# A decoder layer's expert second layer as 32x32 products at sixteen array positions, with x added by an identity product

## The edit

The second layer of each (e, s) is a product of its own, with 32 rows of `inner` and of f2: row position `a` (member of the quad), column position `q` (quad of a set of four), bank `a`. Eight quads (a pair of sets) fill four banks. `y` is now two halves of 256 columns. Of the first half, VectorE and ScalarE each evict two of the four banks of a pair, in pieces of 512 elements; of the second, ScalarE evicts all, and the pairs alternate between two groups of four banks. Relu is one instruction for a quad, and `inner` isn't cleared. The experts are ordered differently in f1, f2 and bias1, and f2 comes in loads of two quads by 256 columns; where they wait and land is changed too. Transposes are eight of 64 columns rather than 32 of 16. Combining is in three column parts (256, 128, 128); in the first two an identity product puts x into the bank first and ScalarE copies the sum out, in the last VectorE adds as before. SyncE's queue stores.

```diff
-            def outer_layer(m):
-                part, q, some = OUTER[m]
...
-                for i in range(some):
-                    columns = slice(i * WIDTHS[part], (i + 1) * WIDTHS[part])
-                    mm = nc.tensor.matmul(out[:, columns], inner[:, q + i, :], f2_at(m)[:, columns],
-                                          start=True, stop=True)
-                mm.then_inc(d_full, 1)
+            def outer_layer(part, m):
+
+                j = m // 2
+                out = banks_of(part, j)
+                if m % 2 == 0:
+                    if part == 0 and j == 0:
...
+                    elif part == 0 or j == 1:
+                        pe.wait_ge(y_taken_v, 2 * (PAIRS if part else j))
+                        pe.wait_ge(y_taken_s, 2 * (PAIRS if part else j))
+                    elif j >= 2:
+                        pe.wait_ge(y_taken_s, 2 * PAIRS + 4 * (j - 1))
+                for q in range(Q):
+                    i = m * Q + q
...
+                    at = i % 2 * WIDTH
+                    for a in range(Q):
+                        mine = slice(a * F, (a + 1) * F)
+                        mm = nc.tensor.matmul(out[q * GROUPS:(q + 1) * GROUPS, a, m % 2 * WIDTH:(m % 2 + 1) * WIDTH],
+                                              inner[mine, i, a * GROUPS:(a + 1) * GROUPS],
+                                              f2_at(part, i // 2)[mine, at:at + WIDTH], start=True, stop=True)
+                if m % 2 == 1:
+                    mm.then_inc(y_full, 1)
...
-            inner_layer(0)
-            inner_layer(1)
-            for q in range(QUADS):
-                if q + 2 < QUADS:
-                    inner_layer(q + 2)
-                outer_layer(q)
-            for m in range(QUADS, len(OUTER)):
-                outer_layer(m)
...
+            for m in range(SETS):
+                for q in range(Q):
+                    inner_layer(m * Q + q)
+                if m > 0:
+                    outer_layer(0, m - 1)
+            outer_layer(0, SETS - 1)
+            for m in range(SETS):
+                outer_layer(1, m)
+
+            for v in range(OUTS):
+                part, n = divmod(v, TILES)
+                first, end, pieces, with_x = COMBINED[part]
...
+                if with_x:
+                    nc.tensor.matmul(out, ident[:], x_rows[:, n, first:end], start=True, stop=False)
                 for g in range(Q):
                     group = n * Q + g
...
+                    mm = nc.tensor.matmul(out[g * TG:(g + 1) * TG], pick[:, group * TG:(group + 1) * TG],
+                                          rows[:, group // 2, first:end, group % 2], start=not with_x, stop=True)
...
+        def evict(copy, part, j, h, e):
+
+            columns = slice(e * EVICTED, (e + 1) * EVICTED)
+            r = (2 * j + h) * Q
+            return copy(y[part][:, columns, r:r + Q].rearrange("p n (m l) -> p n m l", m=2),
+                        banks_of(part, j)[:, 2 * h:2 * h + 2, :].rearrange("p l (m n) -> p n m l", m=2)[:, columns])
...
+            for j in range(PAIRS):
+                dve.wait_ge(y_full, j + 1)
+                for e in range(2):
+                    evict(nc.vector.tensor_copy, 0, j, 0, e).then_inc(y_taken_v, 1)
+
+            dve.wait_ge(y_taken_v, 2 * PAIRS)
+            for part in range(PARTS):
+                dve.wait_ge(y_taken_s, (2 if part == 0 else 6) * PAIRS)
+                for i in range(PIECES):
+                    at = part * WIDTH + i * PIECE
                     nc.vector.transpose(rows[:, :, at:at + PIECE, :].rearrange("p h d e -> p d h e"),
...
+                                        y[part][:, i * PIECE:(i + 1) * PIECE, :]).then_inc(rows_ready, 1)
...
-            act.wait_ge(cleared, 1)
...
+            def activate(i):
+
+                u = hidden_at(i)
                 act.wait_ge(f_full, u + 1)
...
+                nc.scalar.activation(inner[:, i], ps_f[u % 3][:, 0:P], ACT.Relu, bias=bias1[:, i:i + 1]
+                                     ).then_inc(f_free[u % 3], 1)
+
+            for m in range(SETS):
+                for q in range(Q):
+                    activate(m * Q + q)
+                if m >= 3 and m % 2 == 1:
+                    j = m // 2 - 1
+                    act.wait_ge(y_full, j + 1)
+                    for e in range(2):
+                        evict(nc.scalar.copy, 0, j, 1, e).then_inc(y_taken_s, 1)
+            act.wait_ge(y_full, PAIRS)
+            for e in range(2):
+                evict(nc.scalar.copy, 0, PAIRS - 1, 1, e).then_inc(y_taken_s, 1)
+            for j in range(PAIRS):
+                act.wait_ge(y_full, PAIRS + j + 1)
+                for h in range(2):
+                    for e in range(2):
+                        evict(nc.scalar.copy, 1, j, h, e).then_inc(y_taken_s, 1)
```

More of the change, by code:

```diff
@@ L15 @@
 LOWEST = -3.0e38
-F2_HOME, F1_HOME = 25632, 121568
+SPLIT_HOME, F2_HOME, F1_HOME = 8192, 25632, 121568
 class Spaces:
@@ L821, in _ @@
             sp.wait_ge(fc_low, FC_PIECES)
-            for q in range(experts.F2_AHEAD):
-                sp.dma_start(experts.f2[:, q], w["f2"][q][:, 0:D // 2]).then_inc(f_loaded, 16)
+            for q in range(experts.F2_HOME):
+                sp.dma_start(experts.f2[:, q], w["f2"][0, q]).then_inc(f_loaded, 16)
             for q in range(experts.F1_MORE):
@@ L1133, in expert_ffn @@
     GROUPS = B * L // TG
[L1135 to L1139, removed]
-    WARM_UP = 24
[L1141 to L1152, removed]
+    PARTS, SETS = 2, QUADS // Q
+    PAIRS = SETS // 2
+    WIDTH = D // PARTS
+    FIRST, MORE = experts.F1_FIRST, experts.F1_MORE
+    LATE, LAST = FIRST + MORE, FIRST + MORE + TILES
+    HOME, F2_PAIRS = experts.F2_HOME, QUADS // 2
+    SPLIT_RING, F2_RING = 4, 13
+    WARM_UP = 24
+    PIECE = 64
+    PIECES = WIDTH // PIECE
+    EVICTED = WIDTH // 2
+    COMBINED = ((0, 256, 4, True), (256, 384, 6, True), (384, 512, 8, False))
+    OUTS = len(COMBINED) * TILES
     tokens_at = lambda b, k: (b - 1) * (C + 1) + k
@@ L1174, in expert_ffn @@
         split = sb("split", [P, SPLIT_RING, 2, D], F32R)
+        assert SPLIT_HOME == 4 * (C * ES + L + 2 * ES * Q)
         sb("before_f2", [P, F2_HOME // 4 - C * ES - L - 2 * ES * Q - SPLIT_RING * 2 * D])
-        sb("f2_home", [P, F2_RING, WIDTHS[0]])
-        f2_ring = experts.f2
+        sb("f2_home", [P, HOME, 2 * WIDTH])
         wide = sb("wide", [P, C * ES * GROUPS])
-        taken = wide[:].rearrange("p (c a q g) -> p c a q g", c=C, a=Q, q=QUADS)
+        taken = wide[:].rearrange("p (c e g) -> p c e g", c=C, e=ES)
+        by_set = wide[:].rearrange("p (c q j h m l g) -> p c q j h m l g", c=C, q=Q, j=PAIRS, h=2, m=2, l=2)
         rows = wide[:].rearrange("p (h d e) -> p h d e", d=D, e=2)
@@ L1186, in expert_ffn @@
         xnT = inner[:].rearrange("p q n -> p (q n)")[:, 0:C * L].rearrange("p (c n) -> p c n", c=C)
[L1188 to L1192, removed]
-        f1_late = experts.y[:, 0:T * C * P * 2].rearrange("p (b s c n) -> p b s c n", b=B, s=T, c=C)
@@ L1194, in expert_ffn @@
[L1194 to L1219, removed]
+        AREA = QUADS * WIDTH
+        y = [experts.y[:, at:at + AREA].rearrange("p (n r) -> p n r", r=QUADS) for at in (AREA, 0)]
@@ new lines, in expert_ffn, with f1_at @@
+        f1_late = experts.y[:, 0:T * C * P * 2].rearrange("p (b s c n) -> p b s c n", b=B, s=T, c=C)
+        f1_last = experts.f1_last
+        def f1_at(i):
+            if i < FIRST:
+                return experts.f1_first[:, i]
+            if i < LATE:
+                return experts.f1_more[:, i - FIRST]
+            if i < LAST:
+                b, s = divmod(i - LATE, T)
+                return f1_late[:, B - 1 - b, s]
+            return f1_last[:, i - LAST]
+        flat = lambda tile: tile.rearrange("p c n -> p (c n)")
@@ new lines, in expert_ffn, with f2_at @@
+        SECOND_OVER = F2_PAIRS - HOME
+        f2_turn = lambda part, pair: pair - HOME if part == 0 else SECOND_OVER + pair
+        def f2_at(part, pair):
+            if part == 0:
+                return experts.f2[:, pair] if pair < HOME else flat(f1_at(pair - HOME))
+            over = SECOND_OVER + pair
+            if over < LATE:
+                return flat(f1_at(over))
+            if pair < LATE - SECOND_OVER + HOME:
+                return experts.f2[:, pair - (LATE - SECOND_OVER)]
+            return flat(f1_last[:, pair - (LATE - SECOND_OVER + HOME)])
@@ L1220, in expert_ffn, with banks_of @@
+        lower = ctx.enter_context(nc.psum_tensor("ff_lower", [P, Q, 512], F32))
+        upper = ctx.enter_context(nc.psum_tensor("ff_upper", [P, Q, 512], F32))
+        ps_m = [lower[:, 0], lower[:, 1]]
+        ps_d = [lower[:, 2], lower[:, 3], upper[:, 0]]
+        ps_f = [upper[:, 1], upper[:, 2], upper[:, 3]]
+        def banks_of(part, j):
+            return lower if part == 0 or j % 2 == 1 else upper
+        ctrl_loaded, zeroed = sem("ctrl_l"), sem("zeroed")
```

(173 more changed lines are left out.)

38 lines of the change are left out of this document (11 added, 27 removed).

## What the kernel has to compute

```
# x: (16, 512, 512); every core has 2 sequences
x = x + self_attention(layernorm(x))
x = x + cross_attention(ctx_1024, layernorm(x))
x = x + ffn(layernorm(x))

def ffn(x):                          # 32 experts x 4 sets = 128 (e, s), 32 hidden units each
    grouped = x.reshape(B, g, 32, 512)                # groups of 32 tokens
    logits = einsum('bgtd,des->bgtes', grouped, controller) + tie
    perm = (logits == max(logits, over t))            # each (e, s) picks one token of each group
    dispatched = einsum('bgtd,bgtes->bgesd', grouped, perm)
    inner = relu(einsum('bgesd,desf->bgesf', dispatched, f1) + bias)
    intermediate = einsum('bgesf,esfd->bgesd', inner, f2)
    return einsum('bgesd,bgtes->bgtd', intermediate, perm)
```

## The kernel as it stood

| | us |
|---|---|
| time, median of 3 runs (range) | 517.05 (516.49 to 517.7) |
| span of the profiled execution, slowest core | 513.6 |
| spans of the 8 cores | 506.6 to 513.6 |
| TensorE products / weight loads busy | 448.5 / 332.9 |
| VectorE busy | 313.8 |
| ScalarE busy | 315.1 |
| GpSimd busy | 93.6 |

### Profiler output for the unedited kernel

The page is one execution under the profiler, slowest core; times in us unless marked ns, Lnnn a source line. Parts: engine busy times, 40 slices in busy tenths (PEclk is TensorE's granted clock), DMA queues, the critical chain, the costliest instruction groups (busy, mean ns, idle before and its releaser), DMA issues. The chain is left out here.

```text
span 513.6 us, 8877 instructions; the slowest of 8 cores (506.6 to 513.6 us)
## 1 busy us (share of the span) xinstructions
PE 448.5 (87%) x2968; PEld 332.9 (65%) x2968; DVE 313.8 (61%) x688; ACT 315.1 (61%) x898; POOL 93.6 (18%) x90
## 2 busy tenths in 40 slices
PE   4869999989989899998956889888799678999994
PEld 3648886647565757775344557776676455899972
DVE  3655568677767778787548424556632646344795
ACT  2424558777859677977559636664541344888750
POOL 1520200021011001001109313444310434000000
PEclk9669999999999999999986989999999979999998
DMA  8449901864475264700060825000000022489424
GB/s 195 152 98 254 199 7 44 190 171 111 111 196 148 60 158 121 160 3 0 0 202 6 215 76 165 1 1 2 2 0 1 20 83 82 102 217 225 114 72 135
DMA packets 41692, 52.63 MB, mean 102 GB/s; under 512 B 5695, under 2 KB 25279, under 8 KB 41647
## 3 DMA queue, kind: packets, MB, share of 16 engines
q1 hardware_dynamic: 39343, 49.96, 38.6%
q10 hardware_dynamic: 2304, 2.10, 1.2%
HBM read 33.17 MB, written 2.10 MB: 69 GB/s over the span
## 5 line engine op out<-in xcount | busy, mean ns | idle before, releaser
L620 ACT ACTIVATE sa_prob<-sa_prob,sa_top 128x512 f32<-128x512 f32 x128 | 92.1, 721 | 49.8 <-DVE sa_top L532 48.6
L532 DVE CUSTOM_DVE_ANT_0 sa_prob<-sa_ps_s,sa_bias 128x512 f32<-128x512 f32 x128 | 85.5, 687 | 22.2 <-PE sa_ps_s L344 12.1
L354 PEld LDWEIGHTS sa_ps_t<-shared_ident,sa_prob 128*128 128x128 f32 x512 | 59.8, 140 | 37.3 <-ACT sa_prob L620 26.8
L354 PE MATMUL sa_ps_t<-shared_ident,sa_prob 128*128 128x128 f32 x512 | 77.9, 276 | 2.6 <-ACT shared_y L470 2.5
L1083 ACT ACTIVATE ca_prob<-ca_ps_s,ca_ntop 128x120 f32<-128x120 f32 x128 | 44.4, 360 | 39.6 <-DVE ca_ntop L1009 38.5
L344 PE MATMUL sa_ps_s<-sa_stack 128*128 128x512 f32 x128 | 60.4, 474 | 1.8 <-DVE sa_top L532 1.8
L470 DVE COPY shared_y<-sa_ps_t 128x512 f32<-128x512 f32 x62 | 42.7, 689 | 17.9 <-PE sa_ps_t L354 17.6
L936 PE MATMUL ca_ps_m<-ca_fc_split,ca_oT 128*128 128x512 f32 x192 | 50.1, 419 | 1.6 <-ACT shared_y L1069 1.6
L844 POOL TENSOR_TENSOR ca_prob<-ca_prob,ca_rtotal 128x480 f32<-128x480 f32 x32 | 35.3, 1106 | 68.4 <-DVE ca_rtotal L1015 68.4
L318 PE MATMUL sa_ps_m<-early_xT_high,sa_w_parts 128*128 128x512 f32 x128 | 41.8, 409 | 5.7 <-DVE sa_split L505 4.1
L936 PEld LDWEIGHTS ca_ps_m<-ca_fc_split,ca_oT 128*128 128x128 f32 x192 | 37.8, 200 | 12.0 <-ACT shared_y L1069 1.9
(11 more groups left out here) (136 smaller groups left out, 812.8 us busy)
## 6 DMA issues: line engine op xcount, KB each, us to landing
sa_stack<-sa_split SPq DMA_DIRECT2D x128, 128.0 KB, 2.4
sa_bias<-in_skewed SPq DMA_DIRECT2D x16, 448.0 KB, 7.3
late_f<-in_f SPq DMA_DIRECT2D x48, 128.0 KB, 3.7
shared_y<-in_f SPq DMA_DIRECT2D x24, 256.0 KB, 5.0
late_f<-in_f SPq DMA_DIRECT2D x16, 256.0 KB, 6.0
ca_fc<-in_fc SPq DMA_DIRECT2D x1, 2048.0 KB, 11.0
out<-tokens ACTq DMA_DIRECT2D x16, 128.0 KB, 1.9
tokens<-in_x SPq DMA_DIRECT2D x4, 256.0 KB, 3.7
```

The source lines that it names most:

```text
L354: tr = nc.tensor.transpose(ps_t[m % 3][:, t * P:(t + 1) * P], prob[:, h % PROBS, t, j * P:(j + 1) * P], ident[:])
L532: nc.vector.tensor_tensor_reduce(prob[:, hh % PROBS, t, :], ps_s[n % 3][:], bias[:, h % BIASES, off:off + L], -1.0, -LOWEST, ALU.add, ALU.min,
L620: nc.scalar.activation(tile, tile, ACT.Exp, bias=top[:, n % (2 * T):n % (2 * T) + 1], scale=-1.0, accum_out=total[:, cc, t, a:a + 1]).then ...
```

## On the chip

The edit cost 0.51% of the run time.

The changed kernel took 519.61 us (median of 7 runs, 518.14 to 520.9) against 517.0 us (514.91 to 517.7): a ratio of 1.0051, 95% interval 1.003 to 1.0073. It is slower by about half a per cent. Measured again later the ratio was 1.0032 (1.0008 to 1.0056).

What follows compares the result with a forecast made beforehand. TensorE was taken to bound the stage after 438.3 us, then transposes and combining. Stalls +4.9, cheaper products -1.0 and the rest -0.8 gave +3.1 us, less half a microsecond: 519.6 us, 80% range 513.5 to 526 us.

Steps and rivals of the forecast that it cites:

- The bound of the stage: After 438.3 us: TensorE sets the end at 0.89 plus 0.43 us a quad, then VectorE's transposes and the combining products follow.
- The price of a quad's second layer: Expert layer, second-layer products: eight instructions of 44 to 54 ns, 0.40 us per quad, about 1 us saved over the first half.
- The stalls: First half of the columns: ScalarE evicts late when TensorE wants the banks, about 1.7 us three times, 5 us lost.
- The end of the first half: First half of the columns on TensorE: it ends near 485 us, not 481 us.
- What bounds the rest: After the first half: transposes wait for second-half evictions, x added on TensorE is off the path; 27.9 us against 28.7 us.
- The strongest way to the other side: Products at 44 ns or below, ScalarE's copies better hidden: both halves shrink 1.5 to 3 us, about 514 us; faster 0.28.
- The way to over 540 us: Second-layer products: four row positions overlap only by twos, giving over 540 us; no chance of its own, slower in all 0.62.
- the sum: Whole change: +4.9 - 1.0 - 0.8 = +3.1 us, less half a microsecond for fewer, longer transposes.
- the last eight outputs: End of the tail, outputs of 128 columns: 3 us more in words, 3.4 us in the addition to 27.9 us.

## Afterwards

### Why the predicted time was right, and the steps to it were not

The prediction was 519.6 us and the measurement 519.61 us; that the two agree so closely is luck. The direction followed from a gain that was too small and a loss that was partly missed, and they nearly cancel.

The main cause of the outcome: the 32x32 products gain what they should, and two ways in which the change is arranged give it back. ScalarE's late eviction stops TensorE three times, and mending that alone shortened the first half of the expert layer from 42.1 to 37.1 us. The x added on TensorE puts the identity products on the path: leaving them out shortened the way from the first transpose to the last add from 28.4 to 19.8 us, and with VectorE adding x in their place the rest of the stage went from 33.9 to 29.1 us. With both mended the kernel took 507 us where the kernel before takes 515 us (ratio 0.9844). The change lost 1.6 to 2.6 us; either cost alone is larger than that.

- **The bound of the stage.** Said: TensorE sets the end in the first half, then transposes and combining. Right, but the stores behind them are missing (below).
- **The price of a quad's second layer: failed.** Said: 44 to 54 ns for each of its eight instructions, 0.40 us in all, from weight loads at four column positions 44 ns apart. Measured: 32 instructions in 0.64 to 0.72 us, 20 to 23 ns each on the mean, 0.16 to 0.18 us a quad where one whole product takes 0.43 us. The 44 ns was the pace of one stretch, probably set by its longer products, and not a floor of the issue: the 32 weight loads of a set come within 0.23 us in the changed kernel, and in the kernel before, eight loads at four column positions came within 0.16 us later on (the two lines under this item). The Trainium skill, "TensorEngine Tiling (Array Packing)", section Overview, gives up to 16 times as the theoretical speedup where both dimensions are at most 32. The trace agrees as far as 16 x 0.43 = 6.9 us in 0.64 to 0.72 us goes, which is 10 times. With one whole product a quad in its place the first half took 49.1 us instead of 42.1 us.

```profile
445.11 0.23 PEld L1403 LDWEIGHTS ff_lower<-late_f,ff_inner 32*32 32x32 f32 x32
497.71 0.16 PEld L1401 LDWEIGHTS ff_ps_f<-ff_wide,shared_pick 128*32 128x32 f32 x8 [0.67 <-DVE tokens L1507]
```

- **The stalls.** Said: three of about 1.7 us, 5 us lost, read off the order of ScalarE's instructions. Measured: three gaps of 1.47 us and slower products behind them, 5.0 us. Right. The same page of the Trainium skill, section Performance Considerations, warns that tiling doesn't speed up the emptying of the accumulation banks and advises to use both engines for it. The trace agrees, with a refinement: both engines were used here, and when each came to it decided.
- **The end of the first half.** Said: 4 us later (485 us). Measured: the first half took 42.1 us where it took 44.1 us, 2 us less at full clock, and 0.6 us less in the first trace, where six of the eight cores had a lower clock. Wrong, by the products' price. By estimate, 32 quads save 32 x 0.26 = 8.3 us, the stalls take back 5.0 us, and six sets of first layer, 0.2 us longer each behind the small products, take back 1.2 us.
- **What bounds the rest: failed.** Said: the second half's transposes wait for its evictions, and the x added on TensorE is off the path. Measured: the products end at 489.2 us and the evictions at 491.6 us, before VectorE has done the first half's transposes (492.1 us), so VectorE never waits, by 0.5 us; and from 492.1 us TensorE, with 8.4 us of identity products at full clock among its 18 us, is the chain. It had stood idle for 2.95 us, and the granted clock was 0.83 from 490 to 500 us: the first two pairs of identity product and picks took 1.71 and 2.16 us instead of 1.22 us. The lower clock cost about 1.4 us of the 28.4 us between the first transpose and the last add: the one core without it took 26.9 us. From the end of the first half to the last add's end it took 30.1 us (481.8 to 511.9 us), not 27.9 us.
- **The last stores: left out.** From the start of the last add to the end 5.5 us instead of 4.4 us. The last eight adds come 0.23 us apart, and the queue issues a store every 0.47 us, with one that took 1.87 us to issue among the last nine.
- **The strongest way to the other side.** Said: if both halves of the products shrink by 1.5 to 3 us, 514 us. Its condition came true for the products (the second half took 7.4 us, 481.8 to 489.2 us, instead of the 12.8 us said) and not for ScalarE's copies, which hid no better than expected. The time didn't come, since the identity products and the transposes stood where the products had been. The way to over 540 us, positions that overlap only by twos, was far off: 16 products took the time of one and a half.

So the sum had +3.9 us for the first half where the first trace has -0.6 us, and -1.3 us for the rest where it has +2.7 us and +1.1 us for the stores. That is +2.6 us said and +3.2 us measured, less what the slowest core began earlier. The sum also took 3.4 us for the last eight outputs where its own words say 3 us.

### What to carry to other kernels

When an engine is freed, price anew whatever follows it. Here the cheaper products moved the limit to the transposes and then to the combining, onto which the same change had loaded the addition of x. An engine that looks free in the totals (TensorE waiting for transposes) may be the last link once those are done; work put there is on the path from the moment its input comes to the end.

Where one group of accumulation banks is shared, put the eviction in the evicting engine's order as early as its input allows, not at the end of the round in which it is needed: moving two copies ahead of three relus was worth 5 us.

Look at the queue of the last stores too. With x added by VectorE, the last twelve stores went out without a pause, 0.47 us apart, so by that trace a faster end of the arithmetic behind the first of them would have gained nothing.

### What the runs showed of the hardware that wasn't expected

- Sixteen products of 32x32 by 32x256 in float32, at sixteen array positions, took 0.64 us where a single 128x128 by 128x256 one takes 0.43 us: 20 ns an instruction, and the 32 weight loads among them came within 0.23 us.
- Four quads of first layer took 3.77 us behind 32x32 products and 3.57 us behind whole ones, 0.2 us more at each change between the two. The Trainium skill, "TensorEngine Tiling (Array Packing)", section Tiling Modes, says that changing the tiling mode drains the engine; the trace agrees with that, but no run isolates it.
- VectorE's transposes of 2048 elements took 8.90 / 4 = 2.23 us each and those of 512 elements 0.585 us: four times the size at 3.8 times the time, so fewer and longer ones save little.
- A store of the results took SyncE's queue 0.33 us to issue when it had waited for the data and 0.43 us, with the next one 0.47 us after it, when it had not; one of the 24 took 1.87 us. With adds 0.23 us apart the last store was issued 3.6 us after the last add began (511.6 to 515.2 us), with adds 0.43 us apart 1.3 us after it (507.3 to 508.6 us).
- TensorE's granted clock fell to 0.50 (1.2 GHz) in the combining, after waits of 1.2 to 3 us for the transposes, and an output's picks of 128 columns took 0.46 us instead of 0.26 us. Where it went from product to product without a wait, with whole products, it stayed at 1.00.
